# Queries of the last two attention chunks: from four GpSimd multiplications to sixteen on VectorE

## The diff under test

The semaphore later_q_ready and the function later_queries go from GpSimd. VectorE makes the same values with the function queries, in instructions of 288 elements a partition, three, three and two in tiles 4, 5 and 6 for chunk 2, and in tiles 8, 9 and 10 for chunk 3, ahead of the tile's residual sum. TensorE waits for q_ready in every chunk.

```diff
-            def later_queries(n, c):
-                pool.wait_ge(sel_ready_qk, 1)
-                pool.wait_ge(hT_ready, C * (n + 1))
-                pool.wait_ge(scores_done, CT * (n - 1))
-                shape = [P, HPP, CI, IMG]
-                nc.gpsimd.tensor_tensor(qx[n % 2][:, c, :, :].rearrange("p a (i q) -> p a i q", i=CI),
-                                        hT_images[:, c, n * CI:(n + 1) * CI, 0:IMG].unsqueeze(1).broadcast_to(shape),
-                                        sel_qk[:, c, :].unsqueeze(2).unsqueeze(3).broadcast_to(shape),
-                                        ALU.mult).then_inc(later_q_ready, 1)
-
-            LATER = {0: (2, 0), 1: (2, 1), 2: (3, 0), 3: (3, 1)}
             for n in range(NT):
                 inverse_deviation(n)
-                if n in LATER:
-                    later_queries(*LATER[n])
...
             def queries(n, c, a, b):
+                if n >= 2:
+                    dve.wait_ge(scores_done, CT * (n - 1))
                 for i in range(a, b):
                     v.tensor_scalar(qx[n % 2][:, c, i, :].rearrange("p (i q) -> p i q", i=CI),
                                     hT_images[:, c, n * CI:(n + 1) * CI, 0:IMG], sel_qk[:, c, i:i + 1], None,
...
                 if n is not None:
                     normalise(n)
+                k, step = t // CT + 1, t % CT
+                if 2 <= k < len(CHUNKS):
+                    for c, a, b in (((0, 0, HPP - 1),), ((0, HPP - 1, HPP), (1, 0, 2)), ((1, 2, HPP),), ())[step]:
+                        queries(k, c, a, b)
                 residual(t)
...
-                if n < 2:
-                    pe.wait_ge(q_ready, C * HPP * (n + 1))
-                else:
-                    pe.wait_ge(later_q_ready, C * (n - 1))
+                pe.wait_ge(q_ready, C * HPP * (n + 1))
```

More of the change, by code:

```diff
@@ L249, in vit_layer @@
         q_ready = sem("q_ready")
-        later_q_ready = sem("later_q_ready")
         sel_ready_qk = sem("sel_ready_qk")
```

## The computation

```python
h = patches @ W.T + b
h_heads = h.reshape(B, T, 16, 16)
Q, K, V = (h_heads * sign(bv) for bv in (bv_q, bv_k, bv_v))
scores = einsum('bqhd,bkhd->bhqk', Q, K) * 16 ** -0.5
attn = where(causal, sigmoid(scores * 4.0), 0.0)
h = layernorm(h + einsum('bhqk,bkhd->bqhd', attn, V))
h = layernorm(h + top2_of_8_experts(h) + shared_expert(h))   # each silu((x@w1+b1)*(x@w3+b3)) @ w2 + b2
```

## Where the time went without the edit

| what | value |
|---|---|
| time, median of 3 runs | 231.32 us (231.05 to 232.13) |
| the profiled execution: time, span | 232.13 us, 230.3 us |
| granted TensorE clock, mean | 0.986 |
| TensorE matmuls busy | 213.5 us (93%) |
| VectorE busy | 119.2 us (52%) |
| ScalarE busy | 93.3 us (41%) |
| GpSimd busy | 77.8 us (34%) |
| stretch 38.2 to 42.7 us: TensorE, VectorE, ScalarE, GpSimd | 4.50, 2.24, 2.95, 2.81 us of 4.50 |
| stretch 47.2 to 52.0 us: the same | 4.23, 2.54, 2.65, 3.49 us of 4.80 |

### Profiler output for the unedited kernel

The page is one execution under the profiler, slowest core; times in us unless marked ns, Lnnn a source line. Parts: engine busy times, 40 slices in busy tenths (PEclk is TensorE's granted clock), DMA queues, the critical chain, the costliest instruction groups (busy, mean ns, idle before and its releaser), DMA issues.

```text
span 230.3 us, 5444 instructions
## 1 busy us (share of the span) xinstructions
PE 213.5 (93%) x1784; PEld 160.0 (69%) x1785; DVE 119.2 (52%) x343; ACT 93.3 (41%) x209; POOL 77.8 (34%) x114
## 2 busy tenths in 40 slices
PE   8889999999999989999999999999999999999830
PEld 7889876766765557766777777777777777777520
DVE  2789345354469798435354354453453543512761
ACT  4854476566733531316643243342332432311041
POOL 7600117661120002123534444455355442150250
PEclk9999999999999999999999999999999999999995
DMA  6999746554577900110221212212112221015724
GB/s 195 351 367 329 233 132 182 158 169 128 136 235 242 351 0 7 41 46 23 71 70 53 77 52 67 70 46 68 68 46 68 68 53 55 29 46 162 273 69 138
DMA packets 20086, 28.63 MB, mean 124 GB/s; under 512 B 1986, under 2 KB 16547, under 8 KB 20067
## 3 DMA queue, kind: packets, MB, share of 16 engines
q1 hardware_dynamic: 17668, 21.82, 29.6%
q0 software_dynamic: 2400, 6.56, 9.2%
HBM read 22.74 MB, written 5.64 MB: 123 GB/s over the span
## 4 chain that ended last, share of the span: by engine, by line
PE 44%; DMA 4%; DVE 2%; ACT 1%; issue 1%; POOL 1%; SPq 0%; ACTq 0%
PE ps_lo L1189 24%; PE ps_hi L1211 14%; PE ps_hi L1198 3%; DMA gath<-y_rows 3%; PE ps_hi L1176 2%; DMA y_rows<-yb,dest 1%; DVE hT_acc L1033 1%; DVE stats L1040 1%; ACT hT_acc L711 1%; PE ps_lo L1376 0%; POOL rstd L542 0%; PE ps_lo L1371 0%; SPq L424 0%; DVE mv L1042 0%; ACT diag L690 0%
## 5 line engine op out<-in xcount | busy, mean ns | idle before, releaser
L1189 PE MATMUL ps_lo<-w,xT 128*128 x200 | 63.2, 459 | 0.3 <-ACT xT L662 0.3
L884 DVE TENSOR_TENSOR work<-ps_lo,scratch 128x352 f32<-128x352 f32 x50 | 23.9, 520 | 51.0 <-PE ps_lo L1189 51.0
L1189 PEld LDWEIGHTS ps_lo<-w,xT 128*128 128x128 f32 x200 | 37.7, 189 | 17.9 <-issue 0.6
L513 POOL DMA_INDIRECT gath<-h_rows,idx x25 | 24.4, 976 | 63.6 <-PE ps_hi L1176 41.6
L1211 PE MATMUL ps_hi<-w2s,hidT 128*128 x150 | 36.4, 380 | 0.0
L521 POOL DMA_INDIRECT y_rows<-yb,dest x25 | 24.7, 987 | 26.1 <-DVE yb L899 26.1
L1211 PEld LDWEIGHTS ps_hi<-w2s,hidT 128*128 128x128 f32 x150 | 26.8, 191 | 2.6
L662 ACT ACTIVATE xT<-ps_hi 128x256 f32<-128x256 f32 x25 | 9.6, 382 | 46.2 <-PE ps_hi L1176 46.2
L1237 PE MATMUL ps_lo<-h1T,w 128*128 128x384 f32 (+1 forms) x72 | 25.6, 495 | 1.1 <-DVE work L910 1.1
L574 ACT ACTIVATE scratch<-ps_lo 36x576 f32<-36x576 f32 x32 | 20.6, 645 | 11.9 <-PE ps_lo L1113 11.5
L668 ACT ACTIVATE work<-work 128x352 f32<-128x352 f32 x25 | 12.4, 497 | 19.2 <-DVE work L892 19.2
(11 more groups left out here) (173 smaller groups left out, 322.0 us busy)
## 6 DMA issues: line engine op xcount, KB each, us to landing
w<-in_w SPq DMA_DIRECT2D x16, 352.0 KB
scratch<-in_b SPq DMA_DIRECT2D x2, 1408.0 KB, 8.9
gath<-y_rows SPq DMA_DIRECT2D x9, 256.0 KB, 6.3
w2s<-in_w SPq DMA_DIRECT2D x8, 256.0 KB
gath<-in_wp_T SPq DMA_DIRECT2D x2, 864.0 KB, 8.1
gath<-in_wp_T SPq DMA_DIRECT2D x6, 272.0 KB, 4.4
h_rows<-resid SPq DMA_DIRECT2D x9, 128.0 KB, 2.1
gath<-in_wp_T SPq DMA_DIRECT2D x6, 144.0 KB, 4.8
```

Source lines behind the costliest of these rows:

```text
L513: nc.gpsimd.indirect_dma_start(out=xg[:, r % 2, :], out_offset=None, in_=h1_dram, in_offset=bass.IndirectOffsetOnAxis(ap=idx[:, r:r + 1], ...
L884: v.tensor_tensor(dst, ps_lo[:, u * 2 + i, 0:HID], b13[:, bass.ds(e * H2 + i * HID, HID)], ALU.add).then_inc(done, 1)
L1189: last = mm(ps_lo[:, u * 2 + i, 0:HID], xT[:, u, c * P:(c + 1) * P], w13[:, c, bass.ds(e * H2 + i * HID, HID)], start=(c == 0), stop=(c == ...
```

## On the chip

Run time went up by 0.8%.

The changed kernel took 233.37 us (median of 6 runs, 232.93 to 233.99) against 231.58 us for the kernel before, timed beside it (230.81 to 232.28): 1.8 us more, ratio 1.008 with a 95% interval of 1.0052 to 1.0107. That is 1.2 to 2.5 us of loss. The profiled execution took 233.04 us and has a span of 231.2 us. A slow run (one execution of the first experiment, 235.11 us) is left out of every median, ratio and interval here, and the ratios are worked out apart from the medians, so they can differ from their quotient by less than 0.001.

A forecast was written before the change was run, and what follows sets the result against it. The prediction took nearly gapless TensorE in the attention stage as the bound. Late sums of 0.33, 0.05 and 0.43 us made 0.8 us, nothing for the removal: 231.32 + 0.8 = 232.1 us, between 231.2 and 233.3 8 times in 10.

The forecast's parts named there:

- the removal gives nothing: Attention stage: nobody waits for GpSimd's four 2.11 us multiplications, so taking them away gives nothing back.
- the price of the late sums: Attention stage: queries ahead of residual sums delay TensorE by 0.33 us in tile 4, 0.05 in 6, 0.43 in 8.
- Tile 6's term: Tile 6: the residual sum would end at 43.35 against 43.30 for attention, a loss of 0.05 us.
- the step that listed who waits: Tiles given queries: compared each delayed residual sum with TensorE's first work needing it; lost together 0.8 us.
- the tiles called hidden: Tiles 5, 9 and 10: over half a microsecond of other TensorE work follows the sum, so these queries should hide.
- nothing is taken back later: After the attention stage: nothing behind it recovers the lost 0.8 us; a stall there lasts to the kernel's end.
- The slower case that was priced: Six tiles each pay some 0.45 us, 2.7 us in all, giving 234.0 us; slower by over 0.5% had chance 0.37.

The follow-up runs named there:

- the first experiment: The changed kernel with the 16 VectorE query multiplications one tile earlier, still ahead of the residual sum: 232.55 us, ratio 1.0049 to the kernel before.

## Looking back

### Why the prediction was half right: one deadline priced, the other not seen

**The cause of the 1.8 us.** A tile is a pair of images, a chunk four tiles, and the stage runs from TensorE's first work in tile 4 to the first product of the shared expert. TensorE has almost no idle time in the attention stage, and VectorE's new multiplications arrive late at two kinds of work it waits for. The larger part is the first scores of chunk 2: the last two of that chunk's queries stood so late in VectorE's order that TensorE waited 0.99 us for them; from the start of the attention ahead of them to these scores it took 1.69 us instead of 0.63, a loss of 1.06. The first scores of chunk 3 lost 0.28 us in the same way. With the queries made one tile earlier, and nothing else changed, both waits were gone and the stage fell from 29.16 to 27.83 us (26.92 us in the kernel before). The smaller part is the residual sum behind three multiplications of 0.28 us each, which TensorE met late twice, for 0.41 and 0.45 us. With the queries one tile earlier and also behind the residual sum, the kernel took 231.31 us against 231.26 us for the kernel before (ratio 1.0011, 0.9983 to 1.0038), and the stage 27.04 us.

**Right: the removal gives nothing.** The prediction said that no one waited for GpSimd's four multiplications of 2.11 us. With them left out and nothing in their place the kernel took 231.12 us against 231.26, a ratio of 0.9995 with an interval of 0.997 to 1.002, the stage took 26.91 us against 26.92, and the mean of none of VectorE's values, normalisations and residual sums fell by more than 2 ns. The Trainium skill, page SBUF — State Buffer, section "Who interferes with whom", says that a VectorE instruction with at most one SBUF input, outside the two-port modes, does not contend with GpSimd. With this the trace agrees: the residual sum reads one operand from SBUF and one from PSUM, and takes 291 ns with GpSimd's multiplications about and 289 without (means of eight sums). The four of the eight that ran beside a multiplication took 0.30 us each, and the same four 0.29 to 0.30 us without it.

**Right: the price of the late sums.** The prediction compared the end of each residual sum, moved back by the queries ahead of it, with the first work of TensorE that waits for it. It put 0.33 us on the attention behind tile 4's sum, 0.43 us on the transposes of z behind tile 8's, and 0.05 on tile 6: 0.8 us. Tile 6's term could not show, as the scores in front of that attention were late by more. With the queries one tile earlier, where only late sums are left, the stage was 0.91 us longer than before. In the changed kernel itself the two places lost 0.41 and 0.45 us.

**Wrong: the step that listed who waits.** The prediction checked, for each tile that got queries, only when the residual sum would end, and never when the queries themselves are needed. For tile 6 it compared the sum, 43.35, with attention at 43.30 and wrote 0.05 us. But TensorE does the scores of chunk 2 ahead of that attention, at 42.20 in the trace before, right behind the attention of tile 6. The last two queries take the place of the sum that began at 42.50; with 0.57 us for both they end at 43.07. That is 0.87 us too late by the trace before. Measured from start to start it was 1.06 us: the two took 0.62 us instead of 0.57, since one such multiplication lasts 0.36 us from its start to its end and only the start of the next comes after 0.28, and the scores began 0.14 us behind their end. The term left out is larger than the whole sum of 0.8 us.

**Partly wrong: the tiles called hidden.** The prediction said that the queries in tiles 5, 9 and 10 would hide behind more than half a microsecond of other work of TensorE. For tiles 5 and 9 this held; there was no gap behind them. For tile 10 it again looked only at the sum, and the scores of chunk 3 lost 0.28 us waiting for queries. The miss is smaller than in tile 6 because TensorE comes to these scores later. In the trace before, the place of the queries in VectorE's order came 0.93 us after the start of TensorE's attention in tile 6 and 0.96 us in tile 10, but the scores came 0.63 us after it in the one and 1.47 us in the other, where a wait of 0.40 us and the transposes of the normalised rows stand between.

**Right in mechanism: nothing is taken back later.** The prediction let a stall in the attention stage last to the end. The shift between the two profiles was 1.77 us at the end of the attention stage and the same 1.77 us at the last shared product before the final sums, 149 us later. What parts the two profiles outside the stage, 0.47 us at its start and 0.90 us at the final sums, comes from waits in the patch embedding (0.31 to 1.09 us over six profiled kernels) and for expert rows from DRAM (none to 0.89 us), which did not follow where the queries stood.

**The slower case that was priced, and did not come.** 234.0 us was offered for the case that all six tiles pay 0.45 us, because a late sum pushes the values and the normalisation behind it. Two tiles paid about that for their sums, and values pushed back by queries cost 0.12 us once, in the kernel with the queries both earlier and behind the sum. VectorE's added load was not the cost: the same 16 multiplications, in better places, lengthened the stage by 0.12 us instead of 2.24.

The sum by its right terms is 0.41 + 1.06 + 0.45 + 0.28 = 2.2 us, against 2.24 in the stage and 1.2 to 2.5 us in the time. The prediction's 0.8 us was called no change; what came is a loss of 0.5 to 1.1%. The range ended at 233.3, just short of 233.37, since it was drawn around a sum with one deadline too few.

### What to carry to other kernels

When work moves to another engine in program order, make two lists, not one. Who waits for the things that now stand behind it, and when is the moved work itself first needed, by the trace's start of its first reader rather than by the tile number it belongs to? Then use both kinds of slack at once: start as early as the buffer comes free, and stand behind whatever the critical engine needs next; here that turned a 1.8 us loss into none that the times could show (0.4 us less to 0.9 more), and 0.12 us in the stage. An engine's idle share (VectorE was about half busy) says only that such a place may exist.

### What the runs showed of the hardware that was not expected

Little. GpSimd's multiplication took 2.11 us for 1,152 elements a partition, where VectorE's four of 288 elements come at 0.28 us each, 1.14 us: a factor of 1.9. The two are not quite alike: GpSimd's instruction reads two tensors, VectorE's one tensor and one column. The Trainium skill, page GPSIMD Engine Reference, section "Engine selection", gives about twice VectorE's time for elementwise work with two inputs, and the trace agrees. The faster engine still lost in this order of work, since TensorE waited for none of GpSimd's multiplications, and for VectorE's it did.

A wait can bear the wrong name: the 0.34 us ahead of attention stands as "issue" in the trace, yet it was gone in the kernel in which only the residual sum was moved ahead of the queries.
